# One score bank of four through ScalarE instead of two, three row maxima from PSUM, stage orders rewritten

### Which function is being tuned?

```python
qkv = layernorm(x) @ W_attn.T + b_attn
q, k, v = split(qkv, 3)                       # to heads: (32, 16, 128, 8)
q = q * f; k = k * f                          # rotary factor by position
att = einsum('bhqd,bhkd->bhqk', q, k) / sqrt(8)
att = where(causal, att, finfo.min)
att = softmax(att, axis=-1)
y = einsum('bhqk,bhkd->bhqd', att, v)
x = x + y @ W_proj.T + b_proj
x = x + cross_attention(ctx, ctx, layernorm(x))          # softmax over 128 keys, one head
h = layernorm(x)
probs = softmax(h @ router_w.T); rw, sel = top_k(probs, 2)
x = x + sum over sel of rw * expert(h) + sigmoid(h @ gate_w.T) * shared_expert(h)
```

### What was edited?

ScalarE copies only the fourth score bank of a sequence; `s_copy` is half as large. VectorE reads the first three banks from PSUM, and the waits on `copied` count one copy for each sequence. The lists of all engines are rewritten. On TensorE `router` and `project_v` come ahead of `scores_t` instead of behind it, and `turn_ffn` ahead of `turn_x2`. On ScalarE `project_v` is ahead of all `exps`, `turn_y` ahead of `values`. On VectorE `router`, `turn_xprobs` and `route` stand between the third and the fourth maximum, and `norm_ffn` and `norm_xattn` have moved. The output of `values` goes to another shared bank. A number added to all offsets of one engine changes nothing in that engine's order. The hunks for SyncE and GpSimd are left out.

```diff
--- before.py
+++ after.py
@@ -57,85 +57,84 @@
 
 ORDER = {
...
     "PE": [
-        ("turn_x", 2, None, 0),
-        ("ranks", -13, None, 0),
-        ("xproject", -6, None, None),
-        ("project", 1, 0, 0),
-        ("project", 1, 1, 0),
-        ("turn_max", -2, None, None),
-        ("scores", -1, None, None),
-        ("xout", -7, None, None),
-        ("turn_x2", -5, None, None),
-        ("turn_ffn", -8, None, None),
-        ("xscores", -6, None, None),
-        ("turn_y", -4, None, None),
-        ("values", -3, None, None),
-        ("scores_t", -2, None, None),
-        ("project_v", 1, None, None),
-        ("gate_up", -40, None, None),
-        ("router", -8, None, None),
-        ("attn_out", -4, None, None),
-        ("tall_sums", -3, None, None),
-        ("turn_xprobs", -6, None, None),
+        ("turn_x", -4, None, 0),
+        ("xproject", -12, None, None),
+        ("gate_up", -46, None, None),
+        ("project", -5, 0, 0),
+        ("project", -5, 1, 0),
+        ("turn_max", -8, None, None),
+        ("scores", -7, None, None),
+        ("xout", -13, None, None),
+        ("turn_ffn", -14, None, None),
+        ("turn_x2", -11, None, None),
+        ("xscores", -12, None, None),
+        ("turn_y", -10, None, None),
+        ("values", -9, None, None),
+        ("router", -14, None, None),
+        ("project_v", -5, None, None),
+        ("scores_t", -8, None, None),
+        ("attn_out", -10, None, None),
+        ("turn_xprobs", -12, None, None),
+        ("ranks", -18, None, 0),
+        ("tall_sums", -9, None, None),
     ],
     "ACT": [
-        ("turn_max", -3, None, None),
-        ("xproject", -7, None, None),
-        ("turn_x2", -6, None, None),
-        ("copy", -2, 2, None),
-        ("copy", -2, 3, None),
-        ("turn_ffn", -9, None, None),
-        ("values", -4, None, None),
-        ("turn_y", -5, None, None),
+        ("turn_x", 0, None, 0),
+        ("turn_max", -4, None, None),
+        ("split", -24, None, None),
+        ("xproject", -8, None, None),
+        ("copy", -3, 3, None),
+        ("turn_ffn", -10, None, None),
+        ("turn_x2", -7, None, None),
+        ("turn_y", -6, None, None),
+        ("rstd_x", 3, None, 0),
+        ("values", -5, None, None),
+        ("xscores", -8, None, None),
         ("route", -13, None, 0),
-        ("xscores", -7, None, None),
-        ("rstd_ffn", -8, None, None),
-        ("exps", -3, 0, None),
-        ("project_v", 0, None, None),
-        ("exps", -3, 1, None),
-        ("exps", -3, 2, None),
-        ("turn_xprobs", -7, None, None),
-        ("exps", -3, 3, None),
-        ("rstd_xattn", -5, None, None),
-        ("split", -28, None, None),
-        ("turn_x", 2, None, 0),
+        ("project_v", -1, None, None),
+        ("rstd_ffn", -9, None, None),
+        ("exps", -4, 0, None),
+        ("exps", -4, 1, None),
+        ("exps", -4, 2, None),
+        ("turn_xprobs", -8, None, None),
         ("weights", -37, None, None),
-        ("rstd_x", 3, None, 0),
+        ("exps", -4, 3, None),
+        ("rstd_xattn", -6, None, None),
     ],
     "DVE": [
+        ("row_max", -1, 3, None),
+        ("attn_out", -4, None, None),
+        ("norm_ffn", -7, None, None),
+        ("ranks", -12, None, 0),
+        ("tall_sums", -3, None, None),
+        ("norm_xattn", -4, None, None),
+        ("project", 2, 0, 0),
+        ("project", 2, 1, 0),
+        ("row_max", 0, 0, None),
+        ("xout", -6, None, None),
+        ("row_max", 0, 1, None),
+        ("turn_x", 1, None, 0),
         ("row_max", 0, 2, None),
+        ("norm_x_stats", 7, None, 0),
         ("xscores", -5, None, None),
-        ("row_max", 0, 3, None),
-        ("weights", -36, None, None),
-        ("route", -11, None, 0),
-        ("split", -33, None, None),
+        ("weights", -35, None, None),
+        ("split", -32, None, None),
         ("router", -7, None, None),
-        ("attn_out", -3, None, None),
-        ("tall_sums", -2, None, None),
-        ("turn_x", 1, None, 0),
-        ("ranks", -11, None, 0),
-        ("norm_x_stats", 8, None, 0),
-        ("project", 3, 0, 0),
-        ("norm_xattn", -3, None, None),
-        ("project", 3, 1, 0),
         ("turn_xprobs", -5, None, None),
-        ("norm_ffn", -6, None, None),
-        ("row_max", 1, 0, None),
-        ("xout", -5, None, None),
-        ("row_max", 1, 1, None),
+        ("route", -10, None, 0),
     ],
 }
 LATE = {"weights": NJ, "split": 2, "gate_up": 1}
@@ -161,7 +160,7 @@
 FIRST_CONSTS = 4
 STORES = 2
 W_LOADS = 15
-BANK = {"turn_xprobs": 2, "turn_x": 3, "turn_y": 2, "xproject": 0, "attn_out": 3, "values": 0, "xscores": 1, "turn_ffn": 3, "xout": 2, "turn_max": 2, "project_v": 2, "tall_sums": 1, "router": 0, "turn_x2": 0, "ranks": 3, "project": (3, 1)}
+BANK = {"turn_xprobs": 2, "turn_x": 3, "turn_y": 2, "xproject": 0, "attn_out": 3, "values": 3, "xscores": 1, "turn_ffn": 3, "xout": 2, "turn_max": 2, "project_v": 2, "tall_sums": 1, "router": 0, "turn_x2": 0, "ranks": 3, "project": (3, 1)}
 
 
 def bank_fills():
@@ -219,7 +218,7 @@
         q_heads = wide[:, 2 * HJ * GB * T:].bitcast(fp32).rearrange("p (g i t) -> p g i t", g=2, i=HJ)
         wgu_hi = wide[:, 0:E * 2 * FF].rearrange("p (e f) -> p e f", e=E)
         wgu_lo = wide[:, E * 2 * FF:].rearrange("p (e f) -> p e f", e=E)
-        s_copy = sb("s_copy", [T, 2, HJ * T])
+        s_copy = sb("s_copy", [T, HJ * T])
         negmax = sb("negmax", [T, 2, NH])
         max_rows = sb("max_rows", [NH, T], fp32r)
         probs = sb("probs", [T, 2, NH, T])
@@ -412,10 +411,10 @@
                         (name, b), k = BURSTS[last // NJ], last % NJ
                         if name == "scores_t":
                             self.ge(exped, NJ * b + k + 1)
-                        elif k < 2:
+                        elif k < NJ - 1:
                             self.ge(maxed, NJ * b + k + 1)
                         else:
-                            self.ge(copied, 2 * b + k - 1)
+                            self.ge(copied, b + 1)
                 return [SC[score_bank(item, j)] for j in range(NJ)]
 
             def run(self, engine, stages):
@@ -797,7 +796,7 @@
                 if g == 0:
                     pe.wait_ge(wgs_split, 1)
                     pe.wait_ge(maxed, NJ * B)
-                    pe.wait_ge(copied, 2 * B)
+                    pe.wait_ge(copied, B)
                     pe.wait_ge(exped, NJ * B)
                 if g == AHEAD:
                     pe.wait_ge(xe_h, TILES)
@@ -942,7 +941,7 @@
             def copy(b, j):
                 w.ge(scored, NJ * b + j + 1)
                 w.ge(maxed, NJ * (b - 1) + j + 1)
-                act.activation(s_copy[:, j - 2, :], SC[score_bank(("scores", b), j)][:], ACT.Copy).then_inc(copied, 1)
+                act.activation(s_copy[:], SC[score_bank(("scores", b), j)][:], ACT.Copy).then_inc(copied, 1)
 
             def exps(b, j):
                 w.ge(scored_t, NJ * b + j + 1)
@@ -1146,12 +1145,12 @@
                     late_setup()
 
             def row_max(b, j):
-                if j < 2:
+                if j < NJ - 1:
                     w.ge(scored, NJ * b + j + 1)
                     part = SC[score_bank(("scores", b), j)][:]
                 else:
-                    w.ge(copied, 2 * b + j - 1)
-                    part = s_copy[:, j - 2, :]
+                    w.ge(copied, b + 1)
+                    part = s_copy[:]
                 if j == 0:
                     w.bank_read(("turn_max", b - 2))
                 dve.reduce_max(negmax[:, b % 2, j * HJ:(j + 1) * HJ], part.rearrange("p (i t) -> p i t", i=HJ),
```

More of the change, by code:

```diff
@@ L59 @@
     "SP": [
[L60 to L63, removed]
+        ("turn_max", 16, None, None),
+        ("project", 19, 0, 0),
+        ("project", 19, 1, 0),
+        ("turn_x2", 10, None, None),
     ],
     "POOL": [
[L66 to L70, removed]
+        ("scatter", -8, 0, None),
@@ L71 @@
+        ("weights", -30, None, None),
+        ("norm_x", 7, None, 0),
+        ("attn_out", 0, None, None),
+        ("scatter", -7, 1, None),
     ],
     "PE": [
-        ("turn_x", 2, None, 0),
-        ("ranks", -13, None, 0),
-        ("xproject", -6, None, None),
-        ("project", 1, 0, 0),
-        ("project", 1, 1, 0),
-        ("turn_max", -2, None, None),
-        ("scores", -1, None, None),
-        ("xout", -7, None, None),
-        ("turn_x2", -5, None, None),
-        ("turn_ffn", -8, None, None),
```

### Where does the old version spend its time?

One profiled execution on the slowest core, in us unless ns is written; L12 is line 12 of the kernel. 1 busy time (PEld: TensorE's weight loads), 2 busy tenths in 40 slices (PEclk: granted clock), 3 DMA queues, 4 the chain that ended last, 5 costly groups with the idle time before them and its releaser, 6 DMA issues. The chain is left out here.

```text
span 492.9 us, 13724 instructions
## 1 busy us (share of the span) xinstructions
PE 433.7 (88%) x4508; PEld 300.1 (61%) x4508; DVE 356.4 (72%) x1236; ACT 296.6 (60%) x951; POOL 200.7 (41%) x247
## 2 busy tenths in 40 slices
PE   4749799998998998998998988678799999999993
PEld 3414455665565555655655556456688888888783
DVE  5484567687878878778678775789477777777595
ACT  1124677878777876867778785654155555555530
POOL 7510210300720811803704407066256666666481
PEclk9967999999999999999999997858899999999997
DMA  7600001001110111111111101612233333332294
GB/s 193 181 24 22 26 2 49 12 30 34 37 46 29 47 41 41 41 40 46 36 46 34 43 8 57 205 48 80 54 91 89 93 95 98 89 88 77 74 341 130
DMA packets 41605, 34.69 MB, mean 70 GB/s; under 512 B 6465, under 2 KB 36433, under 8 KB 41537
## 3 DMA queue, kind: packets, MB, share of 16 engines
q1 hardware_dynamic: 36478, 24.51, 17.5%
q0 software_dynamic: 4320, 8.99, 5.4%
q10 hardware_dynamic: 738, 0.33, 0.2%
HBM read 17.26 MB, written 12.09 MB: 60 GB/s over the span
## 5 line engine op out<-in xcount | busy, mean ns | idle before, releaser
L591 POOL DMA_INDIRECT xs<-xrow,posu x64 | 64.0, 999 | 148.0 <-DVE rsum L1279 134.3
L610 POOL DMA_INDIRECT ys<-ctx_t,xload x71 | 68.4, 963 | 47.0 <-ACT ctx_t L1044 44.4
L949 ACT ACTIVATE probs<-ps_scores 128x512 f32<-128x512 f32 x128 | 73.4, 612 | 8.8 <-PE ps_scores L711 7.7
L855 PE MATMUL ps_scores<-wide,xe 128*128 x213 | 68.1, 429 | 0.0
L1157 DVE TENSOR_REDUCE negmax<-ps_scores 128x4 f32<-128x512 f32 x64 | 42.8, 676 | 14.8 <-PE ps_scores L684 14.8
L1362 DVE COPY probs<-ps_shared 128x256 f32<-128x256 f32 x71 | 30.1, 424 | 23.3 <-PE ps_shared L863 23.3
L872 PE MATMUL ps_shared<-wd,probs 128*128 x284 | 43.4, 275 | 0.1
L1157 DVE TENSOR_REDUCE negmax<-s_copy 128x4 f32<-128x512 f32 x64 | 42.9, 676 | 0.1
L677 PE MATMUL ps_scores<-wide,qk 32*128 32x512 f32 x256 | 37.4, 655 | 5.9 <-ACT probs L949 4.4
L1034 ACT ACTIVATE xe<-ps_scores 128x128 fp32r<-128x128 f32 x71 | 19.7, 278 | 34.4 <-PE ps_scores L847 34.3
L945 ACT ACTIVATE s_copy<-ps_scores 128x512 f32<-128x512 f32 x64 | 34.6, 597 | 7.6 <-PE ps_scores L684 7.6
(11 more groups left out here) (219 smaller groups left out, 1051.1 us busy)
## 6 DMA issues: line engine op xcount, KB each, us to landing
xload<-xs SPq DMA_DIRECT2D x71, 66.0 KB, 1.9
wide<-qk SPq DMA_DIRECT2D x64, 64.0 KB, 1.9
wide<-ys SPq DMA_DIRECT2D x8, 512.0 KB, 8.5
ctx_t<-in_ctx SPq DMA_DIRECT2D x32, 64.0 KB, 2.2
out_x<-res SPq DMA_DIRECT2D x8, 256.0 KB, 3.1
ys<-ctx_t,xload POOLq DMA_INDIRECT x71, 2.3
wd<-in_L_ffn_w_down SPq DMA_DIRECT2D x8, 128.0 KB, 3.4
xs<-xrow,posu POOLq DMA_INDIRECT x64, 2.3
```

Source lines behind the costliest of these rows:

```text
L591: pool.indirect_dma_start(out=xs, out_offset=bass.IndirectOffsetOnAxis(ap=posu[:, g % 2, k, u:u + 1], axis=0), in_=xrow[:, g % 2, k, u, :] ...
L610: pool.indirect_dma_start(out=ys, out_offset=bass.IndirectOffsetOnAxis(ap=xload_i[:, i % XL, C + 1:C + 2], axis=0), in_=ybuf[:, i % 4, :], ...
L855: mm = pe.matmul(PS[i % 2][:], a[:, i % 4, :], m[:, bass.ds(e, 1), :].rearrange("p a f -> p (a f)"), start=(r == 0), stop=(r == 2))
L949: act.activation(probs[:, b % 2, j * HJ:(j + 1) * HJ, :].rearrange("p a t -> p (a t)"), SC[score_bank(("scores_t", b), j)][:], ACT.Exp)\
```

### How fast was the old version?

| | |
|---|---|
| time, median of 3 | 494.49 us (494.4 to 494.75) |
| the profiled execution | 494.98 us, span 492.9 us |
| TensorE matmul busy | 433.7 us, 88% |
| VectorE busy | 356.4 us, 72% |
| ScalarE busy | 296.6 us, 60% |
| GpSimd busy | 200.7 us, 41% |
| mean granted TensorE clock | 0.949 |

### What did the forecast say?

The prediction took TensorE to bound the attention part. Minus 4.5 us at the ranks matmul, plus 2 in the exps loop and minus about 1 for small waits on a less loaded ScalarE gave 491 us, range 484 to 498.

### What happened to the run time?

The edit cost 1.0% of the run time.

The changed kernel takes 500.39 us (median of 8, from 497.26 to 502.14), the kernel before beside it 494.92 us (10 runs). The ratio is 1.0104, 95% interval 1.0081 to 1.0127. The profiled execution took 498.3 us, so it is one of the quicker ones; its span is 496.3 us and its mean granted clock 0.966.

What follows compares the result with a forecast made beforehand.

Steps and rivals of the forecast that it cites:

- what bounds the stage: Attention part: TensorE sets the pace, busy 32.1 of 34 us; ScalarE's saved 0.60 us copy per sequence is off the path.
- TensorE's own work is unchanged: TensorE in attention: its work stays the same, so the change can win only its idle time, 1.9 us in 34.
- the moved matmuls cost 2 us net: Loop scores_t, exps, scores: router and project_v leave TensorE's wait for exps, ScalarE's chain shortens about equally; 2 us lost net.
- 4.5 us back from the ranks matmul: Ranks matmul, waiting 6.5 us for VectorE in six groups: earlier route gives some 4 to 5 us back.
- The third maximum should just fit: VectorE's third maximum against TensorE's scores_t: it should just fit, with no separate cost in the sum.
- The other side: Attention loop: third maximum ends late or exps lack cover, 0.4 us lost in each of 24 sequences, about 500 us; slower 0.28.

### Why was the prediction wrong, and what the orders and the third maximum cost?

The forecast was 491 us, a gain of 0.7%, with a range up to 498. The kernel took 500.4 us, outside the range and on the other side.

In this section a slot is one sequence's turn in the loop, a plain slot one out of reach of group work (projection, transpose of x, route, ranks), and a group four slots. The loop is cut at two marks on TensorE: the first matmul of `scores` and the first of `scores_t`. A plain slot took 3.80 us from `scores` to `scores_t` and 4.18 us on to the next `scores` before, 4.43 and 4.02 us after; a group took 35.03 us before and 35.99 after.

**Right: what bounds the stage.** The forecast said that TensorE sets the pace of the attention part and that ScalarE's saved copy of 0.60 us per sequence is not on the path. After the change ScalarE is busy 24.4 instead of 26.3 us in 34 us, and nothing got faster by it. It also said that each maximum costs VectorE the same from PSUM as from the copy: 676 against 670 ns. The page "VectorE: DVE Perf Modes" of the Trainium skill, in its section on the perf-mode tier table, gives a reduction only the slowest mode from either memory; the trace agrees.

**Main cause: the new orders, which cost the loss without the third maximum too.** With all new orders and both banks copied by ScalarE again, the kernel took 500.6 us, against 493.9 us for the kernel before. The changed kernel took 500.4 us. From the seventh sequence's `scores` to the last but one's, 24 slots, TensorE needed 212.77 us after and 205.98 before. Of these 6.8 us, 4.1 are TensorE's own busy time (197.42 against 193.34 us, for 2645 matmuls each, at a granted clock of 1.00) and 2.7 are idle time.

**The step that failed first: "TensorE's own work is unchanged".** The matmuls are the same, but not the time that they take in their new order. The lines show the two moved stages in one slot before (`project_v`, L667, then `router`, L784) and after (`router`, L783, then `project_v`, L666), each with the matmul behind them:

```profile
137.19 0.49 PE L667 MATMUL ps_shared<-wvT,xT 128*128 128x128 f32 x2
137.51 0.29 PE L784 MATMUL ps_shared<-wrT,x3T 128*128 128x9 f32 x2
137.66 0.47 PE L742 MATMUL ps_shared<-wpT,ynT 128*128 128x128 f32 x2
```

```profile
146.38 0.39 PE L783 MATMUL ps_shared<-wrT,x3T 128*128 128x9 f32 x2
146.62 0.47 PE L666 MATMUL ps_shared<-wvT,xT 128*128 128x128 f32 x2
147.02 0.51 PE L701 MATMUL ps_scores<-max_row,one_row 1*128 1x512 f32 x4
```

From the start of the pair to the start of what follows it is 0.47 us before and 0.64 after, without a wait in between, and it is so in 23 slots of the stretch. The forecast put this term at nothing; 0.17 us in each of 24 slots is 4.1 us, all that the busy time grew. That the kernel would be 4.1 us faster with the pair turned round, in otherwise the same orders, is not shown.

**Second failed step: the moved matmuls cost 2 us net, since the exps chain gets "about as much shorter".** The two stages had also been cover for TensorE's wait for the exps behind `scores_t`. That part of a plain slot lost 0.47 us of work and shrank by 0.16 us only, so 0.31 us more of it is waiting, while ScalarE's chain lost only one small copy. In the timeline of the changed kernel (start, duration, engine, instruction, idle before):

```profile
157.02 0.43 PE L710 MATMUL ps_scores<-causal,ident 32*32 32x128 bf16 x16
...
157.45 1.58 ACT L948 ACTIVATE probs<-ps_scores 128x512 f32<-128x512 f32 x3 [0.65 <-PE ps_scores L710]
...
158.90 0.30 ACT L988 ACTIVATE xprobsT<-ps_shared 128x128 f32<-128x128 f32 x1
...
159.06 0.63 ACT L948 ACTIVATE probs<-ps_scores 128x512 f32<-128x512 f32 x1
...
159.74 1.14 PE L676 MATMUL ps_scores<-wide,qk 32*128 32x512 f32 x8 [0.20 <-ACT probs L948]
```

ScalarE runs the four exps and one copy to 159.69 us, and TensorE follows at 159.74. With exps over half of the columns this distance was 3.18 us in plain slots, 0.84 less, so there exps held it. Together, 0.64 us more in front of `scores_t` and 0.16 less behind it make a plain slot 0.48 us longer: 0.17 of work and 0.31 of waiting. But only four of the 24 slots are plain after the change. In the groups, where TensorE waits for other things, the exps did not matter: with the narrow ones four slots took the same 35.99 us. Over the 24 slots the listed waits of TensorE for ScalarE grew from 2.2 to 3.6 us.

**Third failed step: 4.5 us back from the ranks matmul.** The forecast saw that `route` comes earlier and that the ranks matmul no longer waits. It does so: 6.5 us of waits became 1.7. But `route` came earlier by going ahead of the fourth maximum, and `turn_max` needs that one. In one group VectorE ends `route` and takes the fourth maximum, and `turn_max` waits 0.93 us for it, right before `scores`:

```profile
186.11 0.24 DVE L1262 TENSOR_TENSOR xrow<-mx,rinv 128x4 f32<-128x4 f32 x2
186.26 0.68 DVE L1156 TENSOR_REDUCE negmax<-s_copy 128x4 f32<-128x512 f32 x1
...
187.09 0.27 PE L692 MATMUL ps_shared<-ident,negmax 128*16 128x128 f32 x1 [0.93 <-DVE negmax L1156]
```

In six of the groups this makes 5.8 us. The wait of the transposes of x for GpSimd grew as well, from 1.6 to 4.2 us. GpSimd's order is new too: it does four scatters instead of three between the ranks and the norm of x, and the transposes come 9.63 us after the ranks matmul (158.26 to 167.89 us) instead of 8.55 (157.10 to 165.65). No run changed GpSimd's order alone. So 4.8 us were gained at the ranks matmul, and 5.8 and 2.6 us were lost at two other places.

**"The third maximum should just fit" was wrong as well, but the new orders hide it.** VectorE's length per maximum did not change, but the time at which the third bank is free did. Before, ScalarE copied that bank while VectorE was at the second maximum, so it was free ahead of `scores_t` (L702):

```profile
151.30 1.08 ACT L945 ACTIVATE s_copy<-ps_scores 128x512 f32<-128x512 f32 x2
```

```profile
151.78 0.66 DVE L1157 TENSOR_REDUCE negmax<-ps_scores 128x4 f32<-128x512 f32 x1
```

```profile
152.65 0.51 PE L702 MATMUL ps_scores<-max_row,one_row 1*128 1x512 f32 x4
```

Now VectorE reaches it last, after the first maximum, three small cross-attention operations and the second maximum, and TensorE may not start `scores_t` before. With the three maxima alone, in the old orders, the distance from `scores` to `scores_t` grew from 3.80 to 4.29 us and the kernel took 503.6 against 493.9 us, 1.9% more. With that third maximum taken over a quarter of the keys it took 492.5 us, and the distance was 3.89 us. So in the old orders the late third maximum costs 0.4 us in each sequence, 11 us in all. The new orders put `router` and `project_v` into that time. The distance is then 4.43 us, all of it work; shortening the third maximum there did not move it, and the kernel took 497.8 us. So the two halves of the change cost 9.7 us (the maxima) and 6.6 us (the orders) when each is made alone, and 5.5 us together: their costs do not add, since the work of one lies in the wait of the other. In plain slots the exchange is even, 4.43 + 4.02 = 8.45 us against 4.29 + 4.18 = 8.47 with the maxima alone in the old orders.

**The other side was named, too small in chance, and its 500 us are in part luck.** The forecast's opposite case had the third maximum late or exps short of cover, 0.4 us in each sequence and 500 us, and was given 0.28. The late third maximum cost that only in the old orders, and exps were short by 0.31 us only in plain slots. The largest part of the loss in the changed kernel, 4.1 of 6.8 us, is work of TensorE that the case did not have.

**Left open.** Why the pair of matmuls takes 0.17 us longer in the other order was not tried. The same new orders give the three-maxima kernel 500.4 instead of 503.6 us although their steady slots are alike (35.99 and 36.02 us for four). In the profiled executions 2.8 us of that lie ahead of the seventh sequence (71.69 against 74.52 us), where the granted clock from 36 to 44 us was 1.00 against 0.63. Why TensorE's clock rose earlier there, and whether it does so in each execution, was not tried. The runs of the changed kernel spread over 1%, those of the kernel before over 0.2% in the same set; the cause of that spread is open as well. Neither putting `router` and `project_v` first in the old kernel nor putting them back in the new one could be timed cleanly, since each broke another agreement on banks or stages: 521.3 and 521.4 us. That the orders alone cost the loss rests on one kernel, the one of 500.6 us.

### What carries over to other kernels?

When a buffer changes hands, price the time at which it is free again, in the order of the engine that now frees it, against the time at which the next writer arrives: equal busy time says nothing about it. A gap filled with work from elsewhere is a gain only if that work was not covering another wait; cut the loop at its two hand-overs and sum both distances before and after. This is what the page "Perfetto Trace Analysis" of the Trainium skill advises under its optimization strategy: find the gaps of the engine that bounds a stage and what blocks it there. Here it has to be done for both gaps of the loop at once. And compare the busy time of the engine that sets the pace over the same number of sequences: the same instructions in a new order took 4.1 us more here, which no list of waits shows.

### What was not expected?

Shortening one maximum by three quarters made the old-order kernel with one copy faster than the kernel before by 0.6% (492.5 against 494.8 us). ScalarE has one copy less there, and VectorE's work is 0.4 us shorter in each sequence; the ranks matmul waited 5.1 instead of 6.5 us in six groups. So the idea behind the change may have something in it if the third maximum can be had earlier, but no run got it earlier with the full maximum.
